# Expert steps of fixed order with row tiles, and norms, pads and routing moved in the phases before, in a one-core vision tower

## The chip, the core and the metric

One core of one Trainium2 chip runs the whole program. The core has five engines with queues of their own: TensorE (PE; its weight loads are shown apart, as PEld), VectorE (DVE), ScalarE (ACT), GpSimd (POOL) and SyncE (SP), which issues DMAs. They meet through semaphores alone. The metric is the device time of one execution in microseconds (us), the median of the runs.

## The reference, cut to what matters

32 images of 25 patches and a class token, so 832 tokens of 192 channels, go through one attention block with layer norm and then a block with two norms in a row, attention and a mixture of 16 experts, each token going to its best two. All in fp32.

```python
h = tok(x)                       # 16x16 patches -> 192 channels, + positions, + class token
h = h + attn(layernorm(h))       # 12 heads of 16, causal
h = h + ffn(layernorm(h))
# ffn: h2 = x + attention(rms_norm(x, w1)); out = h2 + moe_ffn(rms_norm(h2, w2))
probs = softmax(x2d @ w_router); vals, idx = top_k(probs, 2); vals /= sum(vals)
for e in range(16):
    gate, up = split(x2d @ w_gate_up[e], 2)          # 192 -> 2 x 384
    out += combine[:, e:e+1] * ((silu(gate) * up) @ w_down[e])   # 384 -> 192
```

## The kernel before

The tokens lie in 8 tiles of 128 rows (4 images of 26 tokens, each padded to 32 rows), two tiles to a group. Stage A of a group (patches, layer norm, first attention) and stage B (second norms, second attention, router) have 8 phases each. `stages` interleaves them in four pairs: A of group 0 with A of 1, B of 0 with A of 2, B of 1 with A of 3, B of 2 with B of 3. Each engine runs the phases in that order from a hand-written list (`a1` to `a8`, `b1` to `b8`); `routing` hangs work of the first half of the tokens behind a phase of B of group 2.

Phase a8 adds the projection (L893) and normalises twice. Layer norm: DVE takes statistics and writes the variance plus epsilon (L806), POOL raises it to the power of -1/2 (L516, `rstd`), DVE writes `zB` (L811). RMS norm of that: ACT squares `zB` and sums (L674), DVE scales the sum (L818), POOL takes the power again, DVE writes `u` (L899). In b1 PE turns `u` (L1089), after some matmuls whose result is not used (`keep_busy`, L1100), and ACT copies the turned tile (L689). In b2 PE makes values (L1216) and five rope products (L1228), which DVE multiplies (L912) and POOL adds (L555) and spreads (L560). POOL clears the pads of stage B's tiles (L507 to L510) in b1, once for groups 0 to 2 and once for group 3. Phase a2 turns, a3 makes keys, values and queries (L1131, L1136, L1144), a4 the scores (L1158, four column tiles of 32), b5 the second attention's output (L1269, L1275, column tiles of 64), b6 its projection (L1286).

Routing has two halves. `choose` (DVE, L974 to L987) finds the two experts of each token, `place` (DVE, L994 to L1013) its slot in a table sorted by expert, and `scatter` (POOL, L580) writes 16 entries of 128 tokens to the table in DRAM by indirect DMA. `choose(0)` hangs behind phase 1, `place(0)` and `scatter(0)` behind phase 4. After the second half DVE works out lists: for each tile of 128 slots in use, which expert and which place (L1023 to L1046).

An expert step j takes one such tile. POOL gathers its tokens (L596), up to eight ahead, each waiting for the one before. PE turns them in two halves of 96 channels (L1328), ACT copies them (L758), PE makes gate and up, 96 + 96 channels each (L1333, four matmuls of 384 columns, each shown as two passes), ACT takes silu (L762), DVE multiplies (L1053), PE turns the product (L1341), ACT copies (L766), PE goes down to 192 (L1350), DVE scales by the token's weight (L1057), POOL scatters to DRAM (L602). PE's order in step j: turn h of j-1, gate and up of j, turn x of j+1, down of j-1. The expert comes from the list by a register load, 13 steps always run and 15 stand under conditions. SP loads each tile's entries with a register too (L461, L462), all 28, used or not, and after them half of the weights of experts 8 to 15, which take the place of the buffers of the phases; ACT has loaded the other half. PE's first step of such an expert waits for all of them.

## Time and profile before

| | us |
|---|---|
| median of 3 runs | 337.66 (336.48 to 338.42) |
| the profiled execution, and its span | 340.81, 338.9 |
| phases up to the last turned tile | 0 to 214 |
| second half of the routing, PE mostly idle | 214 to 241 |
| 19 expert steps | 241 to 323 |
| last scatter, sums, output | 323 to 339 |

PE is busy for 274.5 us (81% of the span), DVE 149.4, POOL 123.8, ACT 91.5. From 242 to 322 us PE is busy for 78.64 of 80 us. The granted clock is a share of full speed, 1.00 being 2.4 GHz and 0.50 being 1.2 GHz; it is 0.89 on average from 52 to 82 us, 1.00 from 82 to 213, 0.57 from 213 to 235 and 1.00 in the expert steps. Rows of the timeline give the start, the length, the engine and line, what is written from what, how many instructions follow each other in the row, and in brackets the idle time of the engine before it and what ended it.

### The profile page before, as it was taken

The numbers are of one execution on the slowest core, as the hardware profiler recorded it, in microseconds if no ns is written. First come the engines' busy times: TensorE is split into PE (matmuls) and PEld (weight loads), VectorE is DVE, ScalarE is ACT, GpSimd is POOL, SyncE is SP. The second block draws the span as 40 slices with busy tenths as digits, with TensorE's granted clock in tenths as the row PEclk, the third lists the DMA queues.
The fourth block names the chain that finished last, engine by engine and source line by source line (L and its number), as shares of the span: only waits on it lengthen the run. The fifth ranks groups of instructions, "written<-read, shape, count | busy, mean of one in ns | idle before, by whom it ended". The sixth has DMA issues, their size and how long they took to land.

```text
span 338.9 us, 5708 instructions
## 1 busy us (share of the span) xinstructions
PE 274.5 (81%) x1917; PEld 232.9 (69%) x1917; DVE 149.4 (44%) x347; ACT 91.5 (27%) x248; POOL 123.8 (37%) x138
## 2 busy tenths in 40 slices
PE   1999889979889999698999779803899999999900
PEld 0988779868768889487998669703677776777600
DVE  0143845764744568733867843570022222222204
ACT  1016640204532216512100532100233333333200
POOL 5030002573001291011794056063334523666640
PEclk9999999959999999999999999755899999999965
DMA  7301992004500007000000000392111596222226
GB/s 297 156 2 43 390 314 71 2 0 140 140 0 21 0 2 186 2 5 17 1 2 0 3 1 21 96 343 76 37 35 39 163 281 169 72 70 58 62 72 219
DMA packets 16641, 30.56 MB, mean 90 GB/s; under 512 B 6500, under 2 KB 10820, under 8 KB 15780
## 3 DMA queue, kind: packets, MB, share of 16 engines
q1 hardware_dynamic: 11140, 20.43, 20.1%
q0 software_dynamic: 2720, 4.55, 4.8%
q10 hardware_dynamic: 2752, 5.18, 4.5%
q8 instruction: 20, 0.33, 0.4%
q14 instruction: 9, 0.07, 0.1%
HBM read 26.07 MB, written 4.09 MB: 89 GB/s over the span
## 4 chain that ended last, share of the span: by engine, by line
PE 31%; DVE 21%; issue 16%; POOL 14%; DMA 11%; ACT 6%; SPq 0%; POOLq 0%; DVEq 0%; ACTq 0%
PE bank L1228 8%; POOL front L596 4%; POOL slots L580 4%; DMA experts<-wgu 4%; POOL parts L602 3%; PE bank L1244 3%; PE bank L1286 2%; PE bank L1333 2%; POOL rstd_a L516 2%; PE bank L1112 2%; DVE experts L835 2%; DMA front<-fw 2%; DVE experts L951 2%; DMA front<-moe_in,probs_by_key 2%; DVE experts L829 2%
## 5 line engine op out<-in xcount | busy, mean ns | idle before, releaser
L1100 PE MATMUL bank<-constants 128*128 128x96 f32 x376 | 48.4, 289 | 15.3 <-DMA slots<-slot_contents,slot_index 15.3
L1100 PEld LDWEIGHTS bank<-constants 128*128 128x128 f32 x376 | 47.1, 205 | 16.0 <-DMA slots<-slot_contents,slot_index 15.5
L1333 PE MATMUL bank<-experts,probs_by_key 96*128 x152 | 52.3, 487 | 0.6 <-ACT probs_by_key L758 0.6
L596 POOL DMA_INDIRECT front<-moe_in,probs_by_key x27 | 25.9, 958 | 44.8 <-DMA front<-moe_in,probs_by_key 40.1
L1333 PEld LDWEIGHTS bank<-experts,probs_by_key 96*128 96x128 f32 x152 | 27.3, 190 | 16.0 <-issue 0.8
L1053 DVE TENSOR_TENSOR probs_by_key<-bank,probs_by_key 128x384 f32<-128x384 f32 x19 | 10.6, 558 | 59.7 <-PE bank L1333 59.7
L1228 PE MATMUL bank<-experts,front 96*96 96x208 f32 x160 | 31.8, 360 | 2.4 <-DVE experts L912 2.4
L516 POOL TENSOR_TENSOR rstd_a<-variance_a,constants 128x2 f32<-128x2 f32 x12 | 8.3, 694 | 69.6 <-DVE variance_a L806 62.2
L1228 PEld LDWEIGHTS bank<-experts,front 96*96 96x96 f32 x160 | 27.8, 174 | 5.5 <-DVE experts L912 2.8
L580 POOL DMA_INDIRECT slots<-slot_contents,slot_index x16 | 16.1, 1009 | 28.9 <-DVE slot_index L1013 24.6
L912 DVE TENSOR_TENSOR experts<-bank,constants 96x416 f32<-96x416 f32 x40 | 21.1, 580 | 10.8 <-POOL experts L555 10.1
L555 POOL TENSOR_TENSOR experts<-experts 96x416 f32<-96x416 f32 x20 | 21.0, 1067 | 6.3 <-DVE experts L912 6.2
L1350 PE MATMUL bank<-experts,probs_by_key 128*128 x114 | 21.7, 327 | 0.7 <-ACT probs_by_key L766 0.7
L602 POOL DMA_INDIRECT parts<-front,probs_by_key x19 | 18.8, 989 | 5.8 <-issue 4.9
L516 POOL TENSOR_TENSOR rstd_b<-variance_b,constants 128x2 f32<-128x2 f32 x4 | 2.8, 710 | 45.9 <-DVE variance_b L818 45.9
L1350 PEld LDWEIGHTS bank<-experts,probs_by_key 128*128 128x128 f32 x114 | 18.0, 190 | 0.9 <-issue 0.9
L758 ACT ACTIVATE probs_by_key<-bank 96x256 f32<-96x256 f32 x20 | 7.6, 379 | 40.9 <-PE bank L1328 40.9
L869 DVE TENSOR_TENSOR experts<-experts,constants 96x1248 f32<-96x1248 f32 x8 | 12.9, 1652 | 10.1 <-ACT experts L641 10.1
L1057 DVE TENSOR_SCALAR front<-bank,probs_by_key 128x192 f32 (+1 forms) x19 | 7.9, 418 | 17.4 <-PE bank L1350 17.4
L1112 PE MATMUL bank<-front,patches 128*128 128x192 f32 x72 | 15.0, 376 | 0.5 <-DVE embedding_base L846 0.5
L674 ACT ACTIVATE experts<-experts 128x192 f32<-128x192 f32 x16 | 5.7, 358 | 36.0 <-DVE experts L811 19.3
L1112 PEld LDWEIGHTS bank<-front,patches 128*128 128x128 f32 x72 | 14.4, 226 | 1.0 <-DVE embedding_base L846 1.0
(167 smaller groups left out, 442.3 us busy)
## 6 DMA issues: line engine op xcount, KB each, us to landing
experts<-wgu SPq DMA_DIRECT2D x6, 768.0 KB, 8.9
experts<-wgu SPq DMA_DIRECT2D x12, 288.0 KB, 8.8
patches<-xp SPq DMA_DIRECT2D x6, 384.0 KB, 3.8
experts<-wdn SPq DMA_DIRECT2D x1, 2304.0 KB, 16.4
experts<-wdn ACTq DMA_DIRECT2D x8, 288.0 KB, 4.3
front<-fw SPq DMA_DIRECT2D x1, 1840.0 KB, 9.5
experts<-wgu ACTq DMA_DIRECT2D x4, 288.0 KB, 6.6
front<-fw SPq DMA_DIRECT2D x1, 776.0 KB, 8.8
```

What stands on the lines that cost most here:

```text
L516: pool.tensor_tensor(rs[s][:, :], ve[s][:, :], const("neghalf"), ALU.pow).then_inc(rs_ready[n], 1)
L555: pool.tensor_tensor(to, w.tmp[:, n % 2, :, 0], w.tmp[:, n % 2, :, 1], ALU.add).then_inc(rope_add, 1)
L580: pool.indirect_dma_start(slots, bass.IndirectOffsetOnAxis(sidx[:, k, t:t + 1], 0), pay[:, k, t, :], None).then_inc(scattered, 16)
L596: pool.indirect_dma_start(xy[:, j * D:j * D + D], None, moe_in, bass.IndirectOffsetOnAxis(entry[:, j * 3 + 1:j * 3 + 2].bitcast(I32), 0)). ...
L602: pool.indirect_dma_start(parts, bass.IndirectOffsetOnAxis(entry[:, j * 3 + 2:j * 3 + 3].bitcast(I32), 0), xy[:, j * D:j * D + D], None).t ...
L869: last = dve.tensor_tensor(w.kbd[:, c], w.k1[:, c].unsqueeze(2).to_broadcast([C, GI, HC, S]), const("head_of_row", C).unsqueeze(1).unsquee ...
L912: last = dve.tensor_tensor(w.tmp[:, n % 2, m], eo, turn[:, m].unsqueeze(2).to_broadcast([C, 2, GI, S]), ALU.mult)
L1100: mm(bank[:, 0:96], eye, eye[:, 0:96], start=True, stop=True)
L1112: last = mm(w.ps[0][:, D * t:D * t + D], patches(n)[:, 128 * k:128 * k + 128], wpatch[:, k, :], start=(k == 0), stop=(k == PK - 1))
L1228: last = mm(w.ps[(2, 3, 0)[n % 3]][0:C, CT * e:CT * e + CT], wqk2[:, k, (n + 4) % 5, e, :], real(w.fTb, k), start=(k == 0), stop=(k == 1))
L1333: last = mm(ps[2 * half][:, 0:FF], xT[:, 128 * k:128 * k + 128], big[0:C, bass.ds(e * (4 * FF) + (GU0 + 2 * FF * k + FF * half), FF)], sta ...
L1350: last = mm(ps[5][:, 0:D], hT[:, 128 * k:128 * k + 128], big[:, bass.ds(e * (3 * D) + D * k, D)], start=(k == 0), stop=(k == 2))
```

## The change

- **Norms of a8.** The RMS scale is worked out from the same variance (the mean of the squares of a normalised row is v / (v + eps)). DVE writes both sums, one POOL power makes four columns, and DVE writes `u` first, `zB` after it. ACT's squares in a8 are gone, those of b6 stay. For groups 2 and 3 DVE now waits for the DMA and the turn that read the old `u`.
- **Pads.** The clears for groups 0 to 2 move from b1 of group 0 to a3 of group 1 and a6 of group 0. Those of group 3 stay.
- **Routing.** `place(0)` goes behind phase 5, `scatter(0)` behind phase 7.
- **Busy-work.** 18, 0, 18, 0 in b1 become 9, 0, 10, 0; in b7, 4 of group 2 become 0.
- **Expert steps.** Steps 0 to 15 are the first tile of each expert, with fixed addresses; what an expert has beyond 128 tokens comes behind, in up to 12 conditional steps with registers. SP loads the entries of the 16 in four DMAs as soon as the scatters have landed; 12 register loads follow.
- **Channels 128 + 64.** The weights lie as 128 rows by three blocks of 384 columns: gate of the first 128 channels, up of them, and a block with the last 64 channels of gate in rows 0 to 63 and of up in rows 64 to 127. x is turned to 128 and 64 rows; ACT copies the 64 twice, to rows 0 to 63 and 64 to 127 of two blocks that POOL has cleared. In a fixed step the two 64-row matmuls have tile positions (0, 0) and (64, 0) and go to two banks; in a conditional step they take all 128 rows, half of them zero. The turn of the 64 channels is built as a tile of 128 by 64.
- **Late weights.** One semaphore for each of experts 8 to 15, one load of each kind for each.
- **Gathers.** Those beyond tile 16 are conditional on the number of tiles in use.

```diff
+                if n:
+                    last = dve.tensor_scalar(ve[0][:, GT:2 * GT], mom[:, :, 1], 1.0 + RMS_EPS, RMS_EPS * LN_EPS,
+                                             ALU.mult, ALU.add)
...
-                normalise(g, 1, w.hB, w.zB)
-                mean_square(g, 2)
-                for t in range(GT):
-                    last = dve.tensor_scalar(w.u[:, t, :], w.zB[:, t, :], rs[0][:, t:t + 1], None, ALU.mult)
-                last.then_inc(u_ready[0], 1)
+                normalise(w.hB, w.u, GT, u_ready[0])
+                normalise(w.hB, w.zB, 0, z_ready[1])
...
+            def a3(g):
+                if g == 1:
+
+                    pool.memset(B[0].p2[:, :, :, :, S:32], 0.0)
+                    pool.wait_ge(patch_done, 4)
+                    pool.memset(B[0].ot2a, 0.0)
+                    pool.memset(B[0].ot2b, 0.0)
...
-                   [b1, b2, nothing, nothing, nothing, b6, nothing, nothing], {4: scatter})
+            stages([a1, a2, a3, nothing, nothing, a6, nothing, a8],
+                   [b1, b2, nothing, nothing, nothing, b6, nothing, nothing], {7: scatter})
+            pool.wait_ge(pv2_done, 9)
+            pool.memset(xT[:, 128:384], 0.0).then_inc(x_zeros, 1)
...
-                act.activation(xT, ps[6][0:C, 0:256], ACT.Copy).then_inc(xT_ready, 1)
+                act.activation(xT[:, 0:128], ps[6][:, 0:128], ACT.Copy)
+                for half in range(2):
+                    last = act.activation(xT[64 * half:64 * half + 64, 128 + 128 * half:256 + 128 * half],
+                                          ps[6][0:64, 128:256], ACT.Copy)
+                last.then_inc(xT_ready, 1)
...
-                keep_busy(w.ps[0], (18, 0, 18, 0)[g])
+                keep_busy(w.ps[0], (9, 0, 10, 0)[g])
...
+                pe.transpose(ps[6][:, 0:128], xy[:, j * D:j * D + 128], eye)
+                pe.transpose(ps[6][0:64, 128:256], xy[:, j * D + 128:j * D + D], eye).then_inc(xtr_done, 1)
+
+            def gate_and_up(j):
+                if j < E:
+                    a = GU0 + (E - 1 - j) * 3 * FF
+                    for half in range(2):
+                        rows = slice(64 * half, 64 * half + 64)
+                        mm(ps[2 * half][:, 0:FF], xT[rows, 128 + 128 * half:256 + 128 * half],
+                           big[rows, a + 2 * FF:a + 3 * FF], start=True, stop=False, tile_position=(64 * half, 0))
+                    for half, done in enumerate((gate_done, up_done)):
+                        mm(ps[2 * half][:, 0:FF], xT[:, 0:128], big[:, a + FF * half:a + FF * half + FF],
+                           start=False, stop=True).then_inc(done, 1)
+                else:
+                    n = j - E + LISTED
+                    e = pe.value_load(ei[0:1, n:n + 1], min_val=0, max_val=E - 1)
```

How the instructions stand, at three places. First DVE, in a8 of group 1 (the second of the first pair), before:

```order
L893 TENSOR_TENSOR experts<-bank3,experts 128x384 [waits proj_done,hb_ready]
L799 BN_STATS stats<-experts 128x6 [waits h1_ready] x2
L803 BN_AGGR moments<-stats 128x2 [waits st_ready_b]
L803 BN_AGGR moments<-stats 128x2
L806 TENSOR_SCALAR variance_a<-moments 128x2 [waits mom_ready_b]
L811 TENSOR_SCALAR experts<-experts,moments,rstd_a 128x192 [waits rs_ready_1]
L811 TENSOR_SCALAR experts<-experts,moments,rstd_a 128x192
L818 TENSOR_SCALAR variance_a<-meansq_a 128x2 [waits sq_ready_a]
L899 TENSOR_SCALAR experts<-experts,rstd_a 128x192 [waits rs_ready_2]
L899 TENSOR_SCALAR experts<-experts,rstd_a 128x192
```

and now:

```order
L905 TENSOR_TENSOR experts<-bank3,experts 128x384 [waits proj_done,hb_ready]
L814 BN_STATS stats<-experts 128x6 [waits h1_ready] x2
L818 BN_AGGR moments<-stats 128x2 [waits st_ready_b]
L818 BN_AGGR moments<-stats 128x2
L821 TENSOR_SCALAR variance_a<-moments 128x2 [waits mom_ready_b]
L823 TENSOR_SCALAR variance_a<-moments 128x2
L830 TENSOR_SCALAR experts<-experts,moments,rstd_a 128x192 [waits rs_ready_1]
L830 TENSOR_SCALAR experts<-experts,moments,rstd_a 128x192 x3
```

Two waits of DVE have become none, and the first two of the four L830 write the tile that PE turns. Second PE, an expert step of fixed order, before (step 1, from the load of its expert's number; each matmul here is two passes in the trace):

```order
L1357 TENSOR_LOAD lists
L1357 ISA x2
L1358 COMPARE_AND_BRANCH
L1358 UNCONDITIONAL_BRANCH [waits late_in]
L1341 MATMUL bank4<-constants,probs2_by_key 128x128 [waits hh_ready]
L1341 MATMUL bank4<-constants,probs2_by_key 128x128 x2
L1333 ISA [waits xT_ready]
L1333 MATMUL bank0<-experts,probs2_by_key 128x384
L1333 ISA
L1333 MATMUL bank0<-experts,probs2_by_key 128x384
L1333 ISA
L1333 MATMUL bank2<-experts,probs2_by_key 128x384
```

and now, step 1 with its turn of h, its gate and up, the turn of the next x and down:

```order
L1367 MATMUL bank4<-constants,probs2_by_key 128x128 [waits hh_ready]
L1367 MATMUL bank4<-constants,probs2_by_key 128x128 x2
L1350 MATMUL bank0<-experts,probs2_by_key 128x384 [waits xT_ready]
L1350 MATMUL bank2<-experts,probs2_by_key 128x384
L1353 MATMUL bank0<-experts,probs2_by_key 128x384
L1353 MATMUL bank2<-experts,probs2_by_key 128x384
L1342 MATMUL bank6<-constants,front 128x128 [waits gathered]
L1343 MATMUL bank6<-constants,front 64x128
L1378 MATMUL bank5<-experts,probs2_by_key 128x192 [waits hT_ready]
L1378 MATMUL bank5<-experts,probs2_by_key 128x192 x2
```

The loads, branches and register instructions are gone, the two L1350 are the row tiles, and L1343 writes 64 columns of PE. Third POOL, the end of the phases, before:

```order
L580 DMA slots<-slot_contents,slot_index 14848x3 [waits gates_set,idx_ready,fill_set,filled]
L580 DMA slots<-slot_contents,slot_index 14848x3 x7
L516 TENSOR_TENSOR rstd_b<-variance_b,constants 128x2 [waits ve_ready_3]
L570 TENSOR_TENSOR residual<-experts 128x384 [waits x2_ready]
L516 TENSOR_TENSOR rstd_b<-variance_b,constants 128x2 [waits ve_ready_3]
L570 TENSOR_TENSOR residual<-experts 128x384 [waits x2_ready]
L580 DMA slots<-slot_contents,slot_index 14848x3 [waits gates_set,idx_ready,fill_set,filled]
L580 DMA slots<-slot_contents,slot_index 14848x3 x7
```

and now:

```order
L523 TENSOR_TENSOR rstd_b<-variance_b,constants 128x2 [waits ve_ready_3]
L586 TENSOR_TENSOR residual<-experts 128x384 [waits x2_ready]
L523 TENSOR_TENSOR rstd_b<-variance_b,constants 128x2 [waits ve_ready_3]
L586 TENSOR_TENSOR residual<-experts 128x384 [waits x2_ready]
L596 DMA slots<-slot_contents,slot_index 14848x3 [waits gates_set,idx_ready,fill_set,filled]
L596 DMA slots<-slot_contents,slot_index 14848x3 x7
L602 MEMSET probs2_by_key 128x256 [waits pv2_done]
L596 DMA slots<-slot_contents,slot_index 14848x3 [waits gates_set,idx_ready,fill_set,filled]
L596 DMA slots<-slot_contents,slot_index 14848x3 x7
```

Both batches of scatters now stand together behind both rstd, with the clear of x's padded blocks between them.

## Rows read from the trace of the kernel before

**Rows 1.** Page, 40 slices of 8.5 us: granted clock in tenths.

```profile
PEclk9999999959999999999999999755899999999965
```

**Rows 2.** Timeline, DVE, the two norms of group 0; start, length, what.

```profile
53.86 0.67 DVE L811 TENSOR_SCALAR experts<-experts,moments,rstd_a 128x192 f32<-128x192 f32 x2 [0.81 <-POOL rstd_a L516]
...
56.37 0.55 DVE L899 TENSOR_SCALAR experts<-experts,rstd_a 128x192 f32<-128x192 f32 x2 [0.80 <-POOL rstd_a L516]
```

**Rows 3.** Timeline, 61 to 78 us: group 1's norm, pads, rope, group 2.

```profile
61.83 3.93 DVE L899 TENSOR_SCALAR experts<-experts,rstd_a 128x192 f32<-128x192 f32 x2 [0.80 <-POOL rstd_a L516]
...
63.25 2.18 POOL L510 MEMSET probs_by_key<- 128x2496 f32 x1
...
68.76 2.07 DVE L912 TENSOR_TENSOR experts<-bank,constants 96x416 f32<-96x416 f32 x4
69.89 5.86 PE L1228 MATMUL bank<-experts,front 96*96 96x208 f32 x16 [2.44 <-DVE experts L912]
...
77.04 1.65 PE L1131 MATMUL bank<-experts,front 96*96 96x208 f32 x8 [0.68 <-ACT experts L632]
```

**Rows 4.** Timeline, PE, start of group 1's second attention.

```profile
113.79 1.54 PE L1216 MATMUL bank<-front,experts 96*128 96x192 f32 x8 [0.75 <-ACT experts L689]
```

**Rows 5.** Timeline, 162 to 179 us: choice of experts, rope of groups 2, 3.

```profile
162.04 2.73 DVE L981 TENSOR_SCALAR topf<-topi,constants 128x8 f32<-128x8 uint32 x1
...
165.27 2.08 DVE L912 TENSOR_TENSOR experts<-bank,constants 96x416 f32<-96x416 f32 x4
...
171.53 7.20 PE L1228 MATMUL bank<-experts,front 96*96 96x208 f32 x40
```

**Rows 6.** Timeline, 197 to 223 us: end of groups 2 and 3, scatters.

```profile
197.74 1.62 PE L1269 MATMUL bank<-front,experts 128*64 128x416 f32 x8 [1.87 <-DVE front L935]
...
206.14 0.96 POOL L580 DMA_INDIRECT slots<-slot_contents,slot_index  x1 [0.30 <-issue]
207.12 0.74 POOL L516 TENSOR_TENSOR rstd_b<-variance_b,constants 128x2 f32<-128x2 f32 x1
...
213.05 0.64 PE L1089 MATMUL bank<-constants,experts 128*96 128x128 f32 x4 [0.55 <-DVE experts L951]
...
222.30 1.04 POOL L580 DMA_INDIRECT slots<-slot_contents,slot_index  x1 [9.85 <-DVE slot_index L1013]
```

**Rows 7.** Timeline, two expert steps: ACT's copy of x, gate and up.

```profile
302.40 0.38 ACT L758 ACTIVATE probs_by_key<-bank 96x256 f32<-96x256 f32 x1 [1.02 <-PE bank L1328]
...
303.51 2.75 PE L1333 MATMUL bank<-experts,probs_by_key 96*128 x8
...
307.62 2.75 PE L1333 MATMUL bank<-experts,probs_by_key 96*128 x8
```

**Rows 8.** Timeline, PE, column tiles and their neighbours, three narrow windows.

```profile
199.16 0.90 PE L1275 MATMUL bank<-front,experts 128*64 128x208 f32 x8
...
200.00 0.59 PE L1286 MATMUL bank<-front,attended 128*128 128x192 f32 x2
...
34.66 0.50 PE L1100 MATMUL bank<-constants 128*128 128x96 f32 x3
35.09 0.33 PE L1158 MATMUL bank<-experts 96*32 96x156 f32 x2
```

**Rows 9.** Timeline and waits: before the experts, a held gather, the late weights.

```profile
234.54 6.31 PE L1100 MATMUL bank<-constants 128*128 128x96 f32 x32 [15.31 <-DMA slots<-slot_contents,slot_index]
235.46 10.77 SPq L462 DMA_DIRECT2D probs_by_key<-slots  x10
...
281.77 0.96 POOL L596 DMA_INDIRECT front<-moe_in,probs_by_key  x1 [5.70 <-DMA front<-moe_in,probs_by_key]
...
PE bank L1341 <- DMA experts<-wgu: 0.3, 1, 0.3
```

**Rows 10.** Timeline, the last result and its scatter.

```profile
322.28 0.42 DVE L1057 TENSOR_SCALAR front<-bank,probs_by_key 128x192 f32 x1 [1.81 <-PE bank L1350]
...
325.36 0.99 POOL L602 DMA_INDIRECT parts<-front,probs_by_key  x1 [0.30 <-issue]
```

243 lines of the change are left out of this document (121 added, 122 removed).

## The prediction

> **What bounds the kernel now.** I read the busy tenths first, then busy time by stretch, then the chain that ended last, then the timeline of every place where that chain changes engine. PE is busy in nearly every slice up to 214 us, so the dense phases look PE-bound; but the granted clock digits [rows 1] show one slice at the low level (1.2 instead of 2.4 GHz) near 68 to 76 us, and the timeline shows why: a round trip that PE waits out. Three places of the dense part matter, then the routing, then the expert steps, which are PE from end to end, then a tail on POOL.
>
> **The change, part by part.** All times are those of the profiled execution, 340.81 us around a span of 338.9; the median of the shown runs is 337.66. I sum the change in us and subtract it from the median, since what the change touches lies inside the span.
>
> *1. One round trip less per group.* Before, layer norm and RMS norm are two trips through POOL: L811 starts at 53.86, and only L899 at 56.37 makes the tile that PE turns [rows 2]. Now both scales come from one variance, one POOL call makes four columns, and the turned tile is written where L811 stood. The trip saves 56.37 + 0.55 - 53.86 - 0.67 = 2.4 us, less some 0.15 for one more small DVE instruction and a POOL call twice as wide: 2.25. ACT loses its squares, and the old L811 work comes behind, on DVE, 0.67 per group.
>
> What this is worth depends on the place. **Groups 0 and 2 (52 to 82 us).** The second half of the next L899 ends at 65.76 because POOL clears four pad tiles from 61.74 on (the last is the 2.18 us row) and DVE's instruction stays stuck for about 3.4 us [rows 3]. The change moves these clears far forward, to where POOL is idle and DVE runs reduces and two-input operations. So DVE comes to group 2's first sum some 6.5 us earlier, where it meets PE's patch matmuls, which end 2.25 us earlier; its rope multiply L912 moves from 68.76 to about 62.8. PE then finds the multiply done: the 2.44 us wait goes, and with it the reason for the clock's fall. Sixteen L1228 passes took 5.86 us there, 0.35 each [rows 3], against 0.18 each for forty in 7.20 at the full clock [rows 5], so 16 x 0.18 = 2.9 remain. Sum for PE: 2.25 + 2.44 + 2.96 = **7.65 us** at L1131, which waited for ACT's copy of PE's own result, so it follows PE. POOL's rope adds follow L912 and move 6.0, which still leaves them ahead of the score matmuls. If the clock falls all the same, 4.7 is left; if DVE is later than I think, 5: range 4.7 to 8.5. The busy-work in front is halved from 18 to 9 matmuls, so it ends about when the tile arrives.
>
> **Groups 1 and 3 (109 to 116 us).** PE waits 0.75 us for an ACT copy that stands behind the removed squares [rows 4]. PE is busy before and after, so only that goes: **0.7**.
>
> **Groups 2 and 3 (156 to 182 us).** The round trip saves 2.25 again, but the pad clears of group 3 stay where they were, right behind that tile's semaphore. At present they hold up L981 for 2.5 us, to 164.77, and L912 starts at 165.27 [rows 5]. In the new order the late normalise stands at just that point: its second half gets stuck instead, and the choice of experts (about 1.2 us of it ahead of L981) comes after the clears rather than under them. L912 comes to 164.6: **0.7**. If the normalise slips in ahead it is 2.4.
>
> *2. Routing moved.* DVE's slot calculation sat between two copies of group 2 and 3, and PE waited 1.87 us for the later one [rows 6]; one phase later, it does not. PE gains 1.84. POOL's eight scatters of the first half sat ahead of a rstd that had long been due; it ran at 207.12, straight behind the last of them [rows 6]. Moved behind, the rstd of both groups comes on time, and the last turned tile (213.05) comes 3.2 us earlier. But the scatters are now one batch after the last rstd: eight at 0.96 + 0.30 = 1.26 take 10.1 us, a clear of 0.3 comes next, and the second batch starts at about 220, not at 222.30 [rows 6]: **2.2** (1.5 to 3.2). Here POOL is late next, by about a microsecond, not the choice.
>
> *3. First expert tiles.* Their lists no longer come through registers, which spares the first entry load about 0.9 us. PE spins 32 passes for 6.31 us from the same event [rows 9], and they outlast the first gather: **0**. If the gather were late, up to 0.9. Rows per expert by the reference's routing are 31 to 175, three of them above 128: 16 fixed and 3 conditional steps, 19 as before.
>
> *4. A fixed expert step.* A step repeats every 4.11 us (303.51 to 307.62), of which eight L1333 passes, 0.322 each, take 2.58 [rows 7]; PE never waits in it. Now the two 64-row parts stand as row tiles of 64 x 128 next to each other, to two banks. No row of before has row tiles; the nearest are column tiles. Eight L1275 passes of 208 columns, half of them in each of two tiles, take 0.90 us [rows 8]; one by one they would take 8 x 0.175 + 0.16 = 1.56, two at a time 0.86. So they do run two at a time, and I give the row tiles the same: 0.645 saved per step. But the mode costs. Into it: three L1100 passes of 0.27 from 34.66 on take 0.50, so the last starts at 34.89 and the next would at 35.00; the column tiles start at 35.09, with a first pass some 0.02 longer: about 0.12. Out of it: the last column tile starts at 199.16 + 0.90 - 0.34 = 199.72 and streams 0.175; the second full pass starts at 200.00 + 0.59 - 0.33 = 200.26, 0.16 after the first one streams: 0.20 lost [rows 8]. And the step does this twice: the second half of the turned x has 64 columns and is built as a 128 x 64 tile. Four changes are about 0.60, so a fixed step takes 4.11 - 0.645 + 0.60 = 4.06. From step to step 15 times: **0.7**. Ends: changes that cost nothing, 9.7; tiles one after the other, -9.0.
>
> The Trainium skill, "TensorE: Matmul & The Clock Gate", The mechanism, says that matmuls start and end strictly in program order, which here is both passes of one tile, then both of the other. By that rule only one pass of four overlaps, a step takes 4.38, and the whole comes to 329.2; the L1275 row would be 1.04 and is 0.90, so this trace speaks against it for column tiles, and no run here shows row tiles.
>
> ACT copies x in three pieces (one took 0.38 [rows 7]; I take 0.8 for three). In the step these lie beside down and the turn of h, 1.5 us of PE: hidden by 0.3.
>
> *5. Conditional steps.* The three at the end now load the expert's number after their wait for x, not before it. An SP load with its DMA takes 10.77 / 10 = 1.1 us, about 0.7 of it the load [rows 9]; 0.2 of that is exposed, and 0.3 for the 64-column turn: 0.5 x 3 = **-1.5** (0 to -3).
>
> *6. Late weights.* PE's one wait for all of them, 0.3 us [rows 9], goes, as each expert waits for its own: **0.3**. SP comes to them some 17 us earlier, past 12 register loads at 1.1 instead of 28, and so among the first gathers. A gather was held 5.70 us under the old burst [rows 9]. Now four gathers one after the other release the loads, which spreads them, and PE's eighth step is the first that a late gather can hold: I charge nothing, and keep 3 us for it in the range.
>
> *7. Tail.* The last result is ready at 322.28 + 0.42 = 322.70, but POOL's scatter of it starts at 325.36 [rows 10], as POOL is still fetching tiles that no one uses. Those gathers are now conditional: **2.5**.
>
> Sum: 7.65 + 0.7 + 0.7 + 2.2 + 0.7 - 1.5 + 0.3 + 2.5 = 13.25 us. 340.81 becomes 327.6, and 337.66 becomes **324.4 us**.
>
> **Rivals.** *Changes of tile mode cost little.* For it: all weights of a step are at hand, and part of the 0.60 may be weight loading that row tiles do better. Against: three kinds of boundary show it. Price: 0.50 less a step, 7.5 for fifteen, and 0.8 for the conditional ones: 316.1.
>
> *The row tiles do not run side by side* (the change does not do what it says). Half overlapped 324.4 + 15 x 0.322 = 329.2; one after the other 324.4 + 9.7 = 334.1. For it: nothing in this trace ran as row tiles. Against: the 0.90 us row.
>
> *The dense gain is mostly taken back*, because the clock falls there again and DVE is the later one: term 1 is 4.7 less some delay, say 3, and the whole 329.1.
>
> *Slower: the clock falls in the expert steps.* Four drains a step leave gaps in what was unbroken PE work. At the low level passes take double (0.35 for 0.18), so a step takes 3.5 us more. Nineteen such steps give 324.4 + 66 = 390; four use up the 13.25 us gained, and from five on the kernel is slower. Against: PE is still at work for 85% of a step (3.46 of 4.06), and the dense stretches, where it waits too, hold the full clock but for that one slice [rows 1].
>
> **How the numbers follow.** Forecast 0.56; cheap changes of mode 0.18; tiles not side by side 0.15 (half of it half overlapped); dense gain taken back 0.07; clock in the steps 0.03; rest 0.01. The range goes from near the cheap case to just past half overlap: 317 to 330.5. A measurement of this kernel can tell about 0.5% from no change. Faster by more, 0.94; within, 0.03; slower, 0.03.
>
> **What would show it.** Term 1: no slice at the low clock near 70 us, the rope multiply right behind the normalise. Routing: sixteen scatters in one row, PE idle before the experts about as long as before. Steps: a period of 4.06; 3.5 says cheap changes, 4.4 or 4.7 no overlap. Conditional steps: 0.5 us longer than 4.11. Tail: the last scatter within 0.3 us of the last result. I am wrong if the period is outside 3.8 to 4.3, or if L1131 of group 2 moves by less than 5 us.

## The result, and the profile after

| us | before | after |
|---|---|---|
| median of four runs each | 337.64 (336.48 to 338.42) | 325.36 (323.57 to 326.18) |
| profiled execution, its span | 340.81, 338.9 | 326.18, 324.3 |
| PE, DVE, ACT, POOL busy | 274.5, 149.4, 91.5, 123.8 | 267.2, 146.2, 94.7, 116.9 |

The ratio is 0.963 (0.958 to 0.968), a gain of 12.3 us by medians; 324.4 was forecast. The two profiled executions lie 14.6 us apart, since the one of before was some 3 us above its median. The total is as forecast, but two terms missed by about 3 us each, on opposite sides, and the table by stage shows it. The second column is the time before minus the time after at that event; the third is what the stage added.

| event | before, after | ahead by | in this stage | forecast |
|---|---|---|---|---|
| group 2's keys start (L1131, now L1146) | 77.04, 68.72 | 8.32 | 8.06 (0.26 is an earlier start) | 7.65 |
| group 3's keys start | 123.48, 114.17 | 9.31 | 0.99 | 0.7 |
| values by probabilities, group 2 (L1269, now L1284) | 193.56, 184.72 | 8.84 | **-0.47** | 0.7 |
| last scatter to the table issued | 231.68, 219.64 | 12.04 | 3.20 | 2.2 |
| its landing seen, busy-work starts | 234.54, 222.05 | 12.49 | 0.45 | 0 |
| gate and up of step 1 start | 245.52, 236.48 | 9.04 | **-3.45** | 0 |
| gate and up of step 16 start | 307.62, 294.67 | 12.95 | **3.91** | 1.0 (0.7 and 0.3) |
| last result ready | 322.70, 310.94 | 11.76 | -1.19 | -1.5 |
| last scatter of results issued | 325.36, 311.21 | 14.15 | 2.39 | 2.5 |
| end of the span | 338.9, 324.3 | 14.6 | 0.45 | 0 |

The granted clock of the page, 40 slices of 8.1 us:

```profile
PEclk9999999999999999999997899855599999999985
```

The low slice near 70 us [rows 1] is gone, but there are two digits under 9 from 170 to 186 us, where before had none, and the low stretch before the experts reaches into the first step. The timeline of the dense part, first around group 2's first rope products and then at groups 2 and 3 (start, length, engine, line, operands, and in brackets the idle time ahead and what ended it):

```profile
61.81 0.67 DVE L830 TENSOR_SCALAR experts<-experts,moments,rstd_a 128x192 f32<-128x192 f32 x2 [0.81 <-POOL rstd_a L523]
62.39 2.11 DVE L925 TENSOR_TENSOR experts<-bank,constants 96x416 f32<-96x416 f32 x4
60.40 7.20 PE L1243 MATMUL bank<-experts,front 96*96 96x208 f32 x40
68.72 1.65 PE L1146 MATMUL bank<-experts,front 96*96 96x208 f32 x8 [0.68 <-ACT experts L653]
...
148.86 4.70 DVE L830 TENSOR_SCALAR experts<-experts,moments,rstd_a 128x192 f32<-128x192 f32 x4 [1.13 <-POOL rstd_a L523]
155.43 2.07 DVE L925 TENSOR_TENSOR experts<-bank,constants 96x416 f32<-96x416 f32 x4
156.56 3.05 PE L1243 MATMUL bank<-experts,front 96*96 96x208 f32 x16 [0.81 <-DVE experts L925]
172.61 4.11 PE L1259 MATMUL bank<-experts 96*104 96x78 f32 x32 [1.31 <-POOL experts L571]
176.51 1.94 PE L1115 MATMUL bank<-constants 128*128 128x96 f32 x8
```

At 62 us the multiply stands right behind the normalise, and forty passes run in one row of 7.20 us, where before the last sixteen stood behind a wait [rows 3]. At 149 us four normalises take 4.70 us, stuck under POOL's clears, as foretold; the multiply comes at 155.43, which with the 9.31 us gained until group 3's keys is 164.7 on the old scale (164.6 was forecast). What follows was not foretold: PE waits 0.81 us for the multiply, then 1.31 for POOL's rope, and then runs at the low clock (eight busy-work passes take 1.94 us; in the kernel with these clears moved, below, 1.07).

The expert steps, PE, with the busy-work ahead, the first three steps (the third with its turn of h ahead) and the first two conditional ones:

```profile
222.05 7.14 PE L1115 MATMUL bank<-constants 128*128 128x96 f32 x32 [16.02 <-DMA slots<-slot_contents,slot_index]
230.75 1.65 PE L1350 MATMUL bank<-experts,probs_by_key 64*128 64x384 f32 x4 [0.95 <-ACT probs_by_key L770]
236.48 0.92 PE L1350 MATMUL bank<-experts,probs_by_key 64*128 64x384 f32 x4
239.92 0.49 PE L1367 MATMUL bank<-constants,probs_by_key 128*128 128x128 f32 x3
240.34 0.92 PE L1350 MATMUL bank<-experts,probs_by_key 64*128 64x384 f32 x4
241.18 1.56 PE L1353 MATMUL bank<-experts,probs_by_key 128*128 128x384 f32 x4
242.58 0.27 PE L1342 MATMUL bank<-constants,front 128*128 128x128 f32 x1
...
294.67 0.91 PE L1359 MATMUL bank<-experts,probs_by_key 128*128 x2 [0.27 <-issue]
299.29 0.91 PE L1359 MATMUL bank<-experts,probs_by_key 128*128 x2 [0.25 <-issue]
```

Step 0 takes 5.73 us from gate to gate (230.75 to 236.48), where before took 3.88 there. From step 1 on a fixed step repeats every 3.857 us (step 1 starts at 236.48, step 15 at 290.48, fourteen periods). Four row-tile passes, two of them in each tile, take 0.92 us, where four of 0.322 in a row would take 1.45: they do lie side by side. The tail:

```profile
310.52 0.42 DVE L1072 TENSOR_SCALAR front<-bank,probs_by_key 128x192 f32 x1 [1.81 <-PE bank L1378]
311.21 0.96 POOL L617 DMA_INDIRECT parts<-front,probs_by_key  x1 [1.27 <-DVE front L1072]
```

The last scatter follows the last result (310.94) by 0.27 us; it was 2.66 [rows 10].

### The profile page after: what moved, and what is told of

It is laid out like the page before. It is cut to its first block, busy times and chain, and to the rows that moved or that the text cites. A ratio compares the mean times of both kernels' runs of the same rounds, so it can differ in the third digit from the quotient of the medians.

```text
span 324.3 us, 5303 instructions
## 1 busy us (share of the span) xinstructions
PE 267.2 (82%) x1875; PEld 222.7 (69%) x1875; DVE 146.2 (45%) x347; ACT 94.7 (29%) x272; POOL 116.9 (36%) x128
## 3 DMA queue, kind: packets, MB, share of 16 engines
q0 software_dynamic: 2384, 3.86, 3.9%
## 4 chain that ended last, share of the span: by engine, by line
PE 30%; POOL 21%; issue 21%; DVE 16%; DMA 6%; ACT 4%; ACTq 1%; POOLq 0%; SPq 0%; DVEq 0%
POOL front L611 6%; POOL parts L617 5%; PE bank L1127 5%; PE bank L1243 4%; POOL slots L596 4%; PE bank L1301 4%; PE bank L1259 3%; POOL experts L571 3%; PE bank L1115 2%; DVE experts L830 2%; DMA front<-fw 2%; DMA patches<-parts 2%; PE bank L1159 2%; POOL experts L576 2%; DVE experts L847 2%
## 5 line engine op out<-in xcount | busy, mean ns | idle before, releaser
L1115 PE MATMUL bank<-constants 128*128 128x96 f32 x334 | 45.2, 298 | 16.0 <-DMA slots<-slot_contents,slot_index 16.0
L1115 PEld LDWEIGHTS bank<-constants 128*128 128x128 f32 x334 | 43.9, 213 | 16.7 <-DMA slots<-slot_contents,slot_index 16.2
L611 POOL DMA_INDIRECT front<-moe_in,probs_by_key x20 | 19.1, 957 | 36.6 <-DMA front<-moe_in,probs_by_key 30.9
L1353 PE MATMUL bank<-experts,probs_by_key 128*128 128x384 f32 x64 | 26.3, 536 | 0.0
L1378 PE MATMUL bank<-experts,probs_by_key 128*128 128x192 f32 (+1 forms) x114 | 21.8, 328 | 0.7 <-ACT probs_by_key L780 0.7
L523 POOL TENSOR_TENSOR rstd_a<-variance_a,constants 128x2 f32<-128x2 f32 (+1 forms) x8 | 6.9, 859 | 40.6 <-DVE variance_a L821 20.9
L1353 PEld LDWEIGHTS bank<-experts,probs_by_key 128*128 128x128 f32 x64 | 11.4, 198 | 13.8 <-issue 9.8
L1378 PEld LDWEIGHTS bank<-experts,probs_by_key 128*128 128x128 f32 x114 | 18.1, 191 | 0.9 <-issue 0.9
L776 ACT ACTIVATE probs_by_key<-bank 128x384 f32<-128x384 f32 x19 | 9.3, 490 | 24.2 <-PE bank L1353 20.1
L1350 PE MATMUL bank<-experts,probs_by_key 64*128 64x384 f32 x64 | 15.4, 559 | 1.0 <-ACT probs_by_key L770 1.0
L830 DVE TENSOR_SCALAR experts<-experts,moments,rstd_a 128x192 f32<-128x192 f32 x24 | 11.8, 548 | 7.8 <-POOL rstd_a L523 7.8
```

The costliest lines, as they stand in the source:

```text
L611: pool.indirect_dma_start(xy[:, j * D:j * D + D], None, moe_in, bass.IndirectOffsetOnAxis(entry[:, j * 3 + 1:j * 3 + 2].bitcast(I32), 0)). ...
L830: last = dve.tensor_scalar(to[:, t, :], src[:, t, :], mom[:, t, 0:1], rs[0][:, first + t:first + t + 1], ALU.subtract, ALU.mult)
L1115: mm(bank[:, 0:96], eye, eye[:, 0:96], start=True, stop=True)
L1350: mm(ps[2 * half][:, 0:FF], xT[rows, 128 + 128 * half:256 + 128 * half], big[rows, a + 2 * FF:a + 3 * FF], start=True, stop=False, tile_po ...
L1353: mm(ps[2 * half][:, 0:FF], xT[:, 0:128], big[:, a + FF * half:a + FF * half + FF], start=False, stop=True).then_inc(done, 1)
L1378: last = mm(ps[5][:, 0:D], hT[:, 128 * k:128 * k + 128], w, start=(k == 0), stop=(k == 2))
```

## Experiments on the expert steps

The experiments ran beside the kernel before in three comparisons, in which it took 336.30, 337.24 and 337.98 us. A difference of a microsecond or two between medians of different comparisons is therefore not told by the medians, nor by the ratios, whose intervals are 3 to 8 us wide; there the rows decide.

**Row tiles taken away.** In the fixed steps:

```diff
-                        rows = slice(64 * half, 64 * half + 64)
-                        mm(ps[2 * half][:, 0:FF], xT[rows, 128 + 128 * half:256 + 128 * half],
-                           big[rows, a + 2 * FF:a + 3 * FF], start=True, stop=False, tile_position=(64 * half, 0))
+                        mm(ps[2 * half][:, 0:FF], xT[:, 128 + 128 * half:256 + 128 * half],
+                           big[:, a + 2 * FF:a + 3 * FF], start=True, stop=False)
```

> The changed kernel, but in the sixteen fixed steps the two 64-row matmuls are two ordinary ones of 128 rows (the zero halves that the conditional steps use anyway), to the same banks in the same order, no tile positions. Theory: a step of the changed kernel repeats every 3.857 us because the row tiles run two at a time (4 x 0.322 become 2 x 0.322, 0.645 saved) and entering and leaving row tiles costs about 0.2 each (0.395 in all, by the starts of the weight loads). Without them a step is 4.11 again, 15 x 0.25 = 3.8 us more in all: about 329 us. Rival: the shorter step comes from the fixed addresses and the 128 + 64 split itself, not from overlap: the period stays near 3.86 and the time near 325.

Median 329.13 us, 0.979 of before (0.971 to 0.988). Its step, PE:

```profile
237.76 0.49 PE L1366 MATMUL bank<-constants,probs_by_key 128*128 128x128 f32 x3
238.09 1.46 PE L1349 MATMUL bank<-experts,probs_by_key 128*128 128x384 f32 x4
239.38 1.45 PE L1352 MATMUL bank<-experts,probs_by_key 128*128 128x384 f32 x4
240.67 0.27 PE L1342 MATMUL bank<-constants,front 128*128 128x128 f32 x1
241.86 0.49 PE L1366 MATMUL bank<-constants,probs_by_key 128*128 128x128 f32 x3
```

The period is 4.10 us (237.76 to 241.86), so the row tiles are the whole of the shorter step. Side by side with the changed kernel's rows it also prices the change of mode. From the first turn of h to the next group: 0.42 with row tiles, 0.33 without; the first group 0.845 against 1.29, half of which is 0.645; the second 1.395 against 1.29. So 0.09 + 0.20 + 0.105 = 0.395 is lost, about 0.20 on the way in and 0.20 on the way out, and 0.645 saved: 0.25 net, 3.8 us in fifteen steps.

**The narrow turn made wide.** The second turn of x takes channels 64 to 191, 128 columns, and ACT reads the lower half of the bank:

```diff
-                                          ps[6][0:64, 128:256], ACT.Copy)
+                                          ps[6][64:128, 128:256], ACT.Copy)
...
-                pe.transpose(ps[6][0:64, 128:256], xy[:, j * D + 128:j * D + D], eye)
+                pe.transpose(ps[6][:, 128:256], xy[:, j * D + 64:j * D + D], eye)
```

> The changed kernel with the second turn of x made a whole tile of 128 columns (channels 64 to 191; ACT copies the same 64 rows from the lower half of the bank), so that no matmul of a step is narrower than 128 columns. Prediction's step: two of the four mode changes are this turn's, 0.20 to 0.30 us a step together; then the period falls from 3.857 to 3.56 to 3.66. Theory now, from the spacing of 0.108 before and after that turn in the changed kernel's trace: the narrow turn costs nothing, and the period stays 3.86 (within 0.02).

```profile
237.14 0.92 PE L1350 MATMUL bank<-experts,probs_by_key 64*128 64x384 f32 x4
241.00 0.92 PE L1350 MATMUL bank<-experts,probs_by_key 64*128 64x384 f32 x4
```

The period is 3.86 us, the same. The narrow turn costs nothing, and the two changes of mode that the prediction charged to it are not there. (323.75 us, one execution.)

**The load of the expert's number first.** In a conditional step PE's load stands ahead of the turn of h, not behind the wait for x:

```diff
+                e = None
+                if j >= E:
+                    n = j - E + LISTED
+                    e = pe.value_load(ei[0:1, n:n + 1], min_val=0, max_val=E - 1)
                 if j:
                     h_turn(j - 1)
                 pe.wait_ge(xT_ready, j + 1)
-                gate_and_up(j)
+                gate_and_up(j, e)
...
```

> The changed kernel with the load of the expert's number in a conditional step moved ahead of the turn of h and the wait for x. Theory (the prediction's term of the conditional steps): in the changed kernel a conditional step repeats every 4.62 to 4.69 us because PE's queue loads the number while PE stands still (0.25 to 0.32 us idle ahead of L1359, and a first pass 0.1 longer); loaded ahead, the period is 4.2 to 4.3. Rival: PE waits there for ACT's three copies of x, and the period stays above 4.55.

```profile
293.54 0.81 PE L1357 MATMUL bank<-experts,probs_by_key 128*128 x2
297.65 0.81 PE L1357 MATMUL bank<-experts,probs_by_key 128*128 x2
```

The period falls from 4.62 to 4.11 us and the idle time ahead of the first pass is gone: all of the 0.5 us was the load. (322.77 us, one execution.)

## Experiments on the dense part

**Only the pads moved, on the kernel before.** The clears of groups 0 to 2 go to a3 and a6, as in the change; the norms stay.

```diff
-                elif g == 0:
-                    pool.wait_ge(o_done, 1)
-                    pool.wait_ge(patch_done, 4)
-                    pads(B[g])
+            def a3(g):
+                if g == 1:
+                    pool.memset(B[0].p2[:, :, :, :, S:32], 0.0)
...
+            def a6(g):
+                if g == 0:
+                    pool.wait_ge(o_done, 1)
+                    pool.memset(B[0].pbd, 0.0).then_inc(pads_set, 1)
...
```

> The kernel before with one part of the change alone: the clears of the pads for groups 0 to 2 moved forward to where the change has them; the norms keep their two round trips. Theory (the prediction's split of 7.65): DVE's second L899 is not stuck for 3.4 us, the rope multiply comes at about 65.4 instead of 68.76, PE does not wait 2.44 us for it and the clock does not fall (2.9): group 2's first matmul behind its turn moves from 77.04 to about 71.7, and the whole is 5.4 us shorter, about 332.3. Rival: the round trip is what makes PE wait; with the pads alone PE still waits about 2 us, the clock still falls, and the gain is under 1 us.

```profile
61.91 0.55 DVE L908 TENSOR_SCALAR experts<-experts,rstd_a 128x192 f32<-128x192 f32 x2 [0.80 <-POOL rstd_a L516]
65.45 2.07 DVE L921 TENSOR_TENSOR experts<-bank,constants 96x416 f32<-96x416 f32 x4
63.14 7.20 PE L1237 MATMUL bank<-experts,front 96*96 96x208 f32 x40
71.46 1.65 PE L1140 MATMUL bank<-experts,front 96*96 96x208 f32 x8 [0.68 <-ACT experts L641]
```

The stuck row of 3.93 us [rows 3] is one of 0.55, the multiply comes at 65.45, PE does not wait, and group 2's keys start 5.58 us earlier (77.04 to 71.46). Median 332.93 against 336.30 in the same comparison, 0.988 (0.981 to 0.996): 3.4 us less, where 5.4 was expected. By the interval it can be 1.3 to 6.5, so the median alone doesn't refute the 5.4.

**Only the pads back, on the changed kernel.**

```diff
+                elif g == 0:
+                    pool.wait_ge(o_done, 1)
+                    pool.wait_ge(patch_done, 4)
+                    pads(B[g])
...
-            stages([a1, a2, a3, nothing, nothing, a6, nothing, a8],
+            stages([a1, a2, nothing, nothing, nothing, nothing, nothing, a8],
```

> The changed kernel with the pads of groups 0 to 2 cleared in b1 of group 0 again; norms and all else as changed. Theory: the two parts add. The round trip alone brings 2.0 to 2.3 us; the clears stand behind the turned tile's semaphore, DVE's late normalise is stuck under them, the rope multiply is late as before, PE waits about 2.4 us and the clock falls: group 2's first matmul behind its turn comes at 74 to 75 instead of 68.7, and the whole is some 5.5 us longer than the changed kernel, about 331. Rival: the tile that PE waits for is now written first, so what is stuck behind it holds up no one: no loss, 325 to 326.

```profile
58.44 4.58 DVE L835 TENSOR_SCALAR experts<-experts,moments,rstd_a 128x192 f32<-128x192 f32 x4 [1.12 <-POOL rstd_a L523]
67.16 3.05 PE L1248 MATMUL bank<-experts,front 96*96 96x208 f32 x16 [1.97 <-DVE experts L930]
71.33 1.65 PE L1151 MATMUL bank<-experts,front 96*96 96x208 f32 x8 [0.68 <-ACT experts L658]
```

The late normalise is stuck, the multiply is late and PE waits 1.97 us, all as expected; group 2's keys come 2.61 us later than in the changed kernel, 2.21 of it here (the run began 0.40 later). But the sixteen passes behind that wait take 3.05 us, the full clock's time, and not 5.86 as in [rows 3]: here the clock did not fall. Median 326.56, 0.972 (0.964 to 0.979): about 1 us above the changed kernel's medians, and 3 to 4.5 by the ratios to the kernel before (0.963, and 0.958 below); all are under the 5.5 expected. Neither theory holds as it stood: the wait comes back, and in this execution the clock's fall did not come with it.

**Group 3's pads behind the rope.**

```diff
+            def b3(g):
+                if B[g].s == 0:
+                    pads(B[g])
...
-                   [b1, b2, nothing, nothing, nothing, b6, nothing, nothing], {7: scatter})
+                   [b1, b2, b3, nothing, nothing, b6, nothing, nothing], {7: scatter})
```

> The changed kernel with the pads of group 3 cleared behind POOL's rope of group 3 and not in b1, right behind that group's turned tile. Theory: in the changed kernel the late normalise of group 3 is stuck under these clears (four L830 take 4.70 us at 148.86, where 1.25 is usual), so the rope multiply comes at 155.43, PE waits 0.81 us for it, POOL's rope of group 3 ends late, PE waits 1.31 us for that at 172.6, and the clock then falls for 6.8 us (about 2 us lost). With the clears behind, four L830 take about 1.25, the multiply comes at about 152, both waits go, and the clock has no reason to fall: 2 to 4 us less than the changed kernel, 321.5 to 323.5. Rival: the clears at their new place (172 to 176 us) hold up the softmax of group 2 or 3 on DVE, or come too late for group 3's probabilities, and the gain is taken back: 325 or more.

The first row is of the kernel before, the others are of this one.

```profile
182.34 3.16 PE L1244 MATMUL bank<-experts 96*104 96x78 f32 x32 [0.71 <-POOL experts L555]
149.19 1.25 DVE L833 TENSOR_SCALAR experts<-experts,moments,rstd_a 128x192 f32<-128x192 f32 x4 [1.13 <-POOL rstd_a L523]
151.69 7.20 PE L1246 MATMUL bank<-experts,front 96*96 96x208 f32 x40
171.30 3.16 PE L1262 MATMUL bank<-experts 96*104 96x78 f32 x32 [0.71 <-POOL experts L574]
174.29 1.07 PE L1118 MATMUL bank<-constants 128*128 128x96 f32 x8
```

Four normalises take 1.25 us, the wait of 0.81 is gone, that of 1.31 is 0.71, as it was in the kernel before, and the clock stays up. By the rows PE comes to the values by probabilities of group 2 at 182.50, 2.2 us before the changed kernel's 184.72, though group 2's keys stood 0.33 us later (69.05). That is the price of leaving those clears where they were. Median 322.37, 0.960 (0.952 to 0.968), 3.0 us under the changed kernel's 325.36 of another comparison; in the same one the kernel with unused tiles gathered (below), which the rows put 0.34 us behind the changed kernel at the last scatter, took 326.43. The ratios alone (0.960 and 0.963) don't tell the two apart.

**The clock.** The granted clock, again as a share of the full 2.4 GHz, had a mean of 0.73 to 0.86 from 165 to 190 us in eight of the nine profiles in which PE waited about 1.3 us at 171 to 176 us, and 1.00 in the ninth (pads back). It was 1.00 in the two profiles with group 3's pads late. At 60 to 80 us it was 0.83 and 0.91 in the two profiles with a wait of 2.44 or 2.45 (before, and before with conditional gathers), 1.00 with the wait of 1.97, and 1.00 in all without. So the fall comes with the wait, but not in every execution, nor always as long; why one wait is followed by it and another is not, these rows don't settle. The Trainium skill, "TensorE: Matmul & The Clock Gate", Part 1, says that the gate's window runs free and doesn't start with the kernel, so that the same kernel changes level at different places from run to run; these rows agree: in the changed kernel's two profiles the low level ends 14 us behind the start of the busy-work before the experts in one (222.05 to about 236) and about 6.7 us behind it in the other (222.88 to about 229.6).

## Experiments on the routing, the way into the steps and the tail

**Routing back behind phase 4.**

```diff
-                   [b1, b2, nothing, nothing, nothing, b6, nothing, nothing], {7: scatter})
+                   [b1, b2, nothing, nothing, nothing, b6, nothing, nothing], {4: scatter})
...
-                   {1: choose, 5: place})
+                   {1: choose, 4: place})
```

> The changed kernel with the slots of the first half worked out behind phase 4 again and its scatters behind phase 4. Theory (the prediction's term of 2.2): PE waits about 1.9 us again for group 3's copy, the rstd of the last groups stands behind the eight scatters, and the last scatter is issued about 2.2 us later than in the changed kernel (219.64 there): 327.6. Rival: with all else changed, the late part is the choice of experts alone, and the place of the first half is worth under 0.7 us either way.

```profile
171.45 5.10 PE L1259 MATMUL bank<-experts 96*104 96x78 f32 x32 [1.32 <-POOL experts L571]
188.96 1.58 PE L1284 MATMUL bank<-front,experts 128*64 128x416 f32 x8
202.67 0.64 PE L1104 MATMUL bank<-constants,experts 128*96 128x128 f32 x4 [0.54 <-DVE experts L966]
220.35 0.96 POOL L596 DMA_INDIRECT slots<-slot_contents,slot_index  x1 [0.30 <-issue]
```

Median 327.04, 0.970 (0.963 to 0.978); 1.3 to 1.7 us more than the changed kernel's two medians (325.36, and 325.77 below). The mechanism did not show: the wait of 1.9 us at L1284 is not there, because the low clock lasted longer in this execution (32 score passes 5.10 us instead of 4.11, mean clock 0.73) and PE came late enough by itself (DVE's second copy waited 1.24 us for PE). It shows the price of the move, though: from the last turned tile to the last scatter it is 17.68 us here (202.67 to 220.35) and 19.03 in the changed kernel (200.61 to 219.64), since eight scatters are out of the way. What the move is worth was not measured apart from the clock.

**Unused tiles gathered, on the changed kernel.**

```diff
-                if j + AHEAD <= E:
-                    gather_ahead(j + AHEAD)
-                else:
-                    with pool.If(used >= j + AHEAD):
-                        gather_ahead(j + AHEAD)
+                gather_ahead(j + AHEAD)
...
```

> The changed kernel with the gathers beyond tile 16 unconditional, so that POOL fetches the tiles that no one uses, as before the change. Theory (the prediction's term of 2.5): the last scatter is issued 2.4 to 2.7 us behind the last result instead of 0.27 us, and the output follows it: 2.4 us more, about 327.8. Rival: what follows the last scatter waits for the other transfers anyway, and the total moves by less than 1 us.

```profile
309.67 0.42 DVE L1067 TENSOR_SCALAR front<-bank,probs_by_key 128x192 f32 x1 [1.81 <-PE bank L1373]
310.70 0.98 POOL L617 DMA_INDIRECT parts<-front,probs_by_key  x1 [0.30 <-issue]
```

The last scatter is 0.61 us behind the last result, 0.34 more than without. Median 326.43, 0.969 (0.962 to 0.977). So in the changed kernel the conditional gathers are worth about a third of a microsecond at the scatter, not the 2.4 expected.

**Unused tiles left out, on the kernel before.**

```diff
-                if j + AHEAD < STEPS:
-                    pool.wait_ge(gathered, (j + AHEAD) * 16)
-                    gather(j + AHEAD)
+                if j + AHEAD < FEWEST + 1:
+                    pool.wait_ge(gathered, (j + AHEAD) * 16)
+                    gather(j + AHEAD)
+                elif j + AHEAD < STEPS:
+                    with pool.If(used >= j + AHEAD):
+                        pool.wait_ge(gathered, (j + AHEAD) * 16)
+                        gather(j + AHEAD)
```

> The kernel before with one part of the change alone: gathers of tiles that no one uses are left out. Theory: POOL runs behind the results since the burst of weights (12 to 13 us behind at step 6 or 7, by the difference of last-result and scatter rows) and only catches up because a pair of gather and scatter takes less than a step; without the last seven gathers it catches up by step 15, the last scatter is issued within 0.3 us of the last result instead of 2.66 us behind it, and 2.4 us are gained: about 334.9. Rival: the delay comes from the burst alone and stays, as the scatters themselves are late: under 0.7 us.

```profile
319.83 0.42 DVE L1061 TENSOR_SCALAR front<-bank,probs_by_key 128x192 f32 x1 [1.81 <-PE bank L1354]
320.52 0.96 POOL L602 DMA_INDIRECT parts<-front,probs_by_key  x1 [1.27 <-DVE front L1061]
```

Here the same edit does what was forecast: 0.27 us instead of 2.66, and a median of 334.63 against 337.98 (0.989, 0.980 to 0.997). So with either the conditional gathers or the rest of the change nearly all of the delay is gone, and the two don't add. In the kernel before, POOL fell behind when the burst of weights held its gathers (5.70 us [rows 9]) and had not caught up at the end; in the changed kernel the longest such wait is 4.26, and POOL has caught up by itself. That the spread loads are the reason was not tried alone.

**Busy-work ahead of the last scatters.**

```diff
+            pe.wait_ge(x_zeros, 1)
+            keep_busy(ps[7], 32)
             pe.wait_ge(scattered, 16 * TOPK * TILES)
             keep_busy(ps[7], 16)
```

> The changed kernel with 32 more matmuls of busy-work, started as soon as POOL has cleared x's blocks (about 210.7), ahead of the wait for the scatters; the 16 behind that wait stay. Theory: the first expert step runs at the low clock in the changed kernel's profile (from gate and up of step 0 to those of step 1 5.73 us, where a step at the full clock takes 3.5 to 3.9); PE stands still for 16 us before it. If PE works through those 16 us, the clock is up when the steps begin: step 0 in 3.5 to 3.9 us, 1 to 2.5 us less in all, 323 to 324.4. Rival: PE still waits some 2 us for the first gather behind the busy-work, the clock falls there or stays low, and nothing is gained.

The last two rows are POOL's first gather, here and in the changed kernel.

```profile
210.71 9.72 PE L1115 MATMUL bank<-constants 128*128 128x96 f32 x64 [4.66 <-POOL probs_by_key L602]
222.12 5.44 PE L1115 MATMUL bank<-constants 128*128 128x96 f32 x32 [1.69 <-DMA slots<-slot_contents,slot_index]
228.73 0.92 PE L1350 MATMUL bank<-experts,probs_by_key 64*128 64x384 f32 x4 [0.95 <-ACT probs_by_key L770]
232.26 0.92 PE L1350 MATMUL bank<-experts,probs_by_key 64*128 64x384 f32 x4
224.55 0.98 POOL L611 DMA_INDIRECT front<-moe_in,probs_by_key  x1 [3.92 <-DMA probs_by_key<-slots]
226.38 0.98 POOL L611 DMA_INDIRECT front<-moe_in,probs_by_key  x1 [5.78 <-DMA probs_by_key<-slots]
```

Step 0 takes 3.53 us instead of 5.73. Median 322.09, 0.958 (0.950 to 0.965), 3.3 us under the changed kernel's first median, and 4.3 under the 326.43 of the same comparison. The clock did fall once more in the idle 1.69 us, as the rival said, but was up again when the steps began.

The clock is not the whole of it. The landing of the scatters is seen at the same time as in the changed kernel (222.12 and 222.05), but the first gather is issued 1.83 us earlier. Of the four loads of entries, issued together as in the changed kernel, the first lands 1.6 us after its issue and the last 2.6, where the changed kernel has 3.1 to 3.5 for the four. In the traces one thing differs there: a transfer of 16 KB on the queue that the profile calls "instruction" (q8) lies between 223 and 224.5 us in the changed kernel, among the loads, and between 214.2 and 215.5 here, ahead of them. It lies among the loads in all nine profiles of the changed kernel and its variants without the early busy-work, and in eight of these the first load takes 3.4 us or more; in the ninth (the narrow turn made wide) it takes 1.6. That this transfer holds up the loads is likely, not shown.

**The changed kernel again**, with no edit:

> The changed kernel itself once more, beside the others of this call. Both theories: 325.4 (324 to 326.5). Its second profile tells whether the two low-clock stretches of its first one are the same in every execution: theory, the one at 174.6 us stands again where PE waits 1.31 us, and that before the experts ends at another place (in the other kernels it ended 5 to 7 us behind the first busy-work, in the changed kernel 14 us); rival, both stand at the same places.

```profile
222.88 6.99 PE L1115 MATMUL bank<-constants 128*128 128x96 f32 x32 [16.68 <-DMA slots<-slot_contents,slot_index]
231.20 0.92 PE L1350 MATMUL bank<-experts,probs_by_key 64*128 64x384 f32 x4 [0.95 <-ACT probs_by_key L770]
234.73 0.92 PE L1350 MATMUL bank<-experts,probs_by_key 64*128 64x384 f32 x4
```

Median 325.77 (322.02 to 327.18), 0.958 (0.947 to 0.970). The wait of 1.31 us and the fall behind it are there again (mean clock 0.86 from 165 to 190 us), but step 0 took 3.53 us: the low clock in step 0 is not in every execution (step 0 took 6.00 us with the routing back and 5.06 with the load first). From the start of the busy-work to step 1 it is 11.85 us here, 14.43 in the first profile and 10.98 before, so 0.9 of the 3.45 us is lost in each and the rest, 2.6, by the clock. Against this second profile the early busy-work still gains 1.7 us by the rows (222.12 to 232.26 is 10.14), with step 0 at the full clock in both; that part is the earlier gather's and the busy-work's.

**Both together**, group 3's pads late and the early busy-work:

> The changed kernel with the pads of group 3 cleared late and with busy-work ahead of the last scatters, both together. Theory: the two gains (3.0 and 3.3 us in medians) lie in different stretches and add: 319 to 319.5. Rival: both gain by the clock, which then falls elsewhere, and the two together give little more than one: 321.5 or more.

```profile
219.74 6.84 PE L1118 MATMUL bank<-constants 128*128 128x96 f32 x32 [2.09 <-DMA slots<-slot_contents,slot_index]
```

Median **320.75** (319.95 to 321.62), 0.948 (0.941 to 0.955): the best of all, 5.0 us under the changed kernel in the same comparison, between the sum of the two (319 to 319.5) and the rival's 321.5. The low clock returned in the second lot of busy-work (32 passes 6.84 us; 5.44 with the early busy-work alone): from the second lot's start to step 1 it is 11.55 us and not 10.14, which is the 1.4 that the sum lacks. The load ahead of the turn of h, 1.5 us by its rows, is not in it; the three together were not run.

## Why the prediction was right, and where it was not

**The total** (324.4 forecast, 325.36) was right. Up to the last scatter to the table the stages brought 11.8 us, where 11.25 was forecast. That the whole still came within a microsecond is luck: the first step lost 3.45 us where nothing was forecast, the fixed steps brought 3.91 where 1.0 was, and these two errors cancelled.

1. **Round trip and pads, groups 0 and 2.** Right in mechanism and, in the profile, in size: 8.06 for 7.65. The pads alone bring 5.58 of it, which is the 2.44 and the 2.96 of the working, and what is left, 2.5, is that of the norms (2.25 there). What doesn't hold is the step that carried 2.96 us of clock from one execution to the median. With the pads back PE waited 1.97 us and the clock didn't fall, and the medians give the pads 3.4 us on the old kernel and about 1 on the new (3 to 4.5 by the ratios), where the working has 5.4. The intervals are wide, so how much less a fall of the clock is worth in the median than in one profile stays open.
2. **Groups 1 and 3**: 0.99 for 0.7.
3. **Groups 2 and 3**: -0.47 for +0.7. The working placed DVE's multiply to 0.1 us, and behind it PE was indeed ahead: at the passes behind the rope products (L1317, now L1332) by 10.33 us (169.78 and 159.45), 1.02 more than at group 3's keys. The step that failed is that the working stopped there and didn't ask what a later multiply does to POOL's rope behind it. PE waits 1.31 us for that rope in place of 0.71, so it is 9.73 ahead at the second lot of scores (182.34 and 172.61), and the clock's fall behind that wait takes 0.89 more up to the values (8.84). The experiment's expectation put the fall at 2 us. The passes themselves do lose that and more, but at the full clock PE waits twice for DVE in that stretch (0.76 and 0.77 us, before the change too), and these waits are gone. The rival "the dense gain is taken back, because the clock falls there again" named the right mechanism, for the wrong place and with 0.07. Group 3's pads late shows it (2.2 us by the rows, 3.0 by medians).
4. **Routing**: 3.20 for 2.2, at the upper end of its bounds. POOL was late next, as said; what the part is worth by itself stays open.
5. **First tiles**: -3.45 for 0. Up to the turn of x 0.91 us is lost, from there to step 0 0.69, in step 0 1.85. The loads of entries came in later: from the landing of the scatters to the first gather it is 4.33 us (222.05 to 226.38), where it was 2.83 (from 234.54 [rows 9] to 237.37), so 1.5 was lost where 0.9 was to be won. PE's busy-work hid this gather only because it ran at the low clock for 7.14 us; where it ran shorter (5.87 us with the routing back, 6.57 with the load first), PE waited 1.10 and 0.64 us for the gather. And the 0 missed ACT's three copies in the first step (a wait of 0.95 for 0.57) and the clock in step 0 (5.73 us, and 3.53 in the second profile).
6. **Fixed steps**: 3.857 us for 4.06, a gain of 3.8 for 0.7. The overlap was priced right (0.645). Of four changes of mode only two cost anything, 0.20 each. The wrong step was to read the price of a 128 x 64 tile off [rows 8], where column tiles that lie side by side follow one another, and to charge it to one narrow turn by itself. The Trainium skill, "TensorEngine Tiling (Array Packing)", Key Properties, says that a change of tiling mode drains the engine; the row tiles' 0.20 in and out agrees, and at the narrow turn no drain shows. The rivals fell with the period: 3.5 (changes cheap, 316.1) and 4.4 or 4.7 (half or not side by side) are both further from 3.857 than 4.06 is. The rival of a low clock in the steps fell too: from 242 to 306 us it is 1.00.
7. **Conditional steps**: -1.5 for -1.5 (1.19 in the stage, and 0.33 of it in the first one's start, counted in the stage before). The size is right by luck: all of it is the load, as the third experiment shows, not 0.2 load and 0.3 turn.
8. **Late weights** 0.45 for 0.3. **Tail** 2.39 for 2.5, right in size, but the unused tiles are not its sole cause: leaving them out does all of it on the old kernel, and the rest of the change does 2.05 of it without that. Which part of the rest was not tried.

## To carry to other kernels

Where one engine gets ahead of another, follow the late one past its next instruction, through every engine that waits for it, until no wait is longer than before; here most of the cost lay two engines further on, in PE's wait for POOL's rope and in what the clock did behind it. Row tiles gave what they overlap (0.645 us) less about 0.4 us for a way in and out together, so gather such passes in one place. A fall of the clock in one profile belongs in a range, not in the sum, until a second profile shows it. Where a first step waits for data, look at every transfer of that time, not only at the one it waits for.

## What was not expected of the hardware

- A price of row tiles of 0.20 us on the way in and 0.20 on the way out (steps of 3.857 us with them, 4.10 without, where 0.645 overlaps), and none for a single 64-column turn between full tiles (3.86 us with it wide).
- Entries of 1.5 KB from the table landed 1.7 us (median) after their issue one by one. Four loads issued together, two of them of 10.5 KB in pieces of 12 bytes, landed after 3.1 to 3.5 us in the changed kernel, and after 1.6 to 2.6 with the early busy-work, where the 16 KB transfer of the instruction queue was past.
- The same wait of 1.3 us of PE was followed by the low clock in eight profiles of nine.
